# Transformer block on eight cores: gates as rows, single-tile counts and a new order of work

## The chip, the cores and the metric

One Trainium2 chip, eight cores. Each core computes one of the eight sequences of the batch; there is no traffic between the cores. The metric is the device time of the slowest core in microseconds (us), shown before as the median of three runs. A trace comes from one profiled execution, on its slowest core; "the span" is the time from that core's first to its last instruction, and the time of an execution is somewhat longer.

## The reference

For each sequence x of 1024 tokens by 128 features, cut to what matters:

```python
mod = (silu(c) @ wmod).reshape(6, 128)          # per sequence
sa, ca, ga, sb, cb, gb = mod
ga = (2 * (ga >= 0) - 1) * max(abs(ga), 0.25)   # gb likewise
h = layernorm(x) * (1 + ca) + sa
q, k, v = h @ Wq.T + bq, h @ Wk.T + bk, h @ Wv.T + bv
x = x + ga * (softmax(causal(q @ k.T) / sqrt(128)) @ v)
h = layernorm(x) * (1 + cb) + sb
y = square(relu(h @ W_fc.T)) @ W_proj.T         # 128 -> 512 -> 128
x = x + gb * spikes(y) / 5     # five steps of a leaky integrator with reset; counts from 0 to 5
```

The count of spikes depends on y alone, so both kernels compare y with five thresholds worked out beforehand and add up the comparisons.

## The kernel before, in words

The 1024 tokens are eight tiles of 128, and two tiles make a chunk (four chunks). Everything stays in SBUF; the engines run five hand-written instruction lists, which wait for each other by semaphores. Nothing is scheduled at build time: the order in the text of each engine's block is the order of execution.

*Names of the steps.* TensorE's work is a list of steps, named by tuples: ("M",) the product of the query and key weights; ("MODA",) and ("MODB",) the modulation columns; ("QBIAS",) the query bias; ("VALUE",) the value weight times a diagonal of the first gate; ("ROWS",) three rows copied to all partitions (bias, second gate, its inverse); ("T1", c) the transposes of a normalised chunk; ("Q", c) the projection of a chunk of keys; ("V", c) its values; the scores of tile t, ("S", t) in the new kernel; ("PT", t, h) the transposes of four blocks of probabilities; ("A", t) attention of tile t; ("T2", c) transposes after the second norm; ("FC", c, u) half of the first feed-forward product of a chunk; ("DN", o) the second product. `WORK_ORDER` (L117) lists all but the scores, and each takes a bank of PSUM: the scores have four of the eight banks for themselves, the other steps go round the other four (`place`, L130), and the second products take over score banks at the end.

*Precision.* Where float32 accuracy is wanted, operands are split into a high and a low part and three products are added (`three`, L302). ScalarE makes the high part of a key (L637), a whole copy (L640), and POOL the low part (L1041); ScalarE makes the high part of a query (L653), VectorE its low part (L825).

*Start.* SyncE loads x of chunk 0, the bias and c columns, the modulation weights in two parts, the other chunks of x, and the weights; ScalarE loads the query and key weights (L271 to L287, L698). VectorE takes layer norm statistics of a chunk (L804 to L811), POOL the power -1/2 (L1024), and ScalarE or VectorE normalises (L647, L820). VectorE ends the silu of c (L761 to L765). The modulation comes out of TensorE as columns, one value on each partition. The gates are clamped on columns (L779 to L785), made into diagonals (L792, L794), and TensorE brings them into the value weight (L398) and into rows (L406 to L409). Products of constants (L352, L358) fill TensorE in between.

*Middle.* Scores of a tile (L439, mask L442), negated maximum on VectorE (L830), exponential on ScalarE (L659), transposes (L448), copies on either engine, attention (L471), residual on VectorE (L856), second norm (L804, L865), transposes (L479), split h (L679, L681 on ScalarE, L1047 on POOL), first product (L304 to L306), relu (L687), squares on ScalarE or VectorE (L694, L886).

*End.* POOL begins the count of a tile as x divided by the scaled gate (L1063), VectorE adds five comparisons to it (L879), in a part of one or two tiles (`PARTS`, L75: seven parts, one of two tiles), and POOL, or VectorE for the last part, multiplies by the gate (L1070, L898). SyncE stores each part (L276).

```python
    PARTS = [[0, 1], [1, 1], [2, 2], [4, 1], [5, 1], [6, 1], [7, 1]]
...
            def value_weight():
...
                pe.wait_ge(gate_step, 7)
                mm(dst[:, 0:D], wv_sb[:, :], diag_ga[:, :], start=True, stop=True).then_inc(work_ready, 1)
...
            statistics1(2)
            normalise1(1)
            modulation_b()
            m_low_part()
            gate_diagonals()
```

## Time and profile before

| what | value |
|---|---|
| median of three runs | 58.05 us (57.83 to 58.2) |
| profiled execution | 57.85 us |
| its span, slowest core (core 2) | 56.1 us (cores: 55.1 to 56.1) |
| TensorE busy | 50.1 us, 89% of the span |
| VectorE busy | 39.3 us, 70% |
| ScalarE busy | 31.1 us, 55% |
| POOL busy | 24.3 us, 43% |
| granted TensorE clock | 1.000 on core 2; median 1.000 on its die, 0.984 on the other |
| loaded and stored | 1.64 MB read, 0.52 MB written |

In the traces PE is TensorE, PEld its weight loads, DVE VectorE, ACT ScalarE, POOL GpSimd, SP SyncE; "SPq" and "ACTq" are the engines' DMA-issuing instructions. A row of the timeline gives start, duration, engine, line of the kernel, operation, what is written and what is read, the count, and in brackets the idle time before it with what ended it. A busy TensorE is not TensorE at its peak. One float32 product of 128x128 appears as two matrix instructions.

### The profile page before, as it was taken

The page shows a single profiled execution, that of the slowest core. Times are in us where ns is not written, and L with a number is a line of the kernel's source. Part 1 is how long each engine was busy: PE and PEld are TensorE (multiplying, and loading weights), DVE is VectorE, ACT ScalarE, POOL GpSimd, SP SyncE. Part 2 cuts the span into 40 slices and gives each one's busy share as a digit, 9 for nine tenths or more (in the row PEclk, how much of TensorE's full clock was granted, in tenths as well). Part 3 has the DMA queues.
Part 4 walks back from the last instruction along what each step waited for, and adds up shares of the span by engine and source line. Part 5 has one row for each costly group of instructions (what it writes and reads, how often), then busy time and mean ns, then how long its engine had stood idle before and what let it go on. Part 6 is the DMA issues. An engine that isn't in the chain of part 4 may idle for free.

```text
span 56.1 us, 1188 instructions; the slowest of 8 cores (55.1 to 56.1 us)
## 1 busy us (share of the span) xinstructions
PE 50.1 (89%) x377; PEld 43.9 (78%) x378; DVE 39.3 (70%) x145; ACT 31.1 (55%) x71; POOL 24.3 (43%) x50
## 2 busy tenths in 40 slices
PE   4999999998999999999999999999999999996000
PEld 3776666627999879898699999999998999994000
DVE  0008332999682996998985885588699649989950
ACT  1701480877869647936958695307986938800000
POOL 6603340554630899500050045450990699530610
PEclk9999999999999999999999999999999999999999
DMA  0459796100000000000000000000000000221041
GB/s 0 125 123 202 182 235 229 75 0 0 0 0 12 0 0 0 12 0 0 0 0 0 0 12 0 0 0 0 0 0 0 0 6 12 72 69 47 0 140 47
DMA packets 3238, 2.24 MB, mean 40 GB/s; under 512 B 416, under 2 KB 2848, under 8 KB 3232
## 3 DMA queue, kind: packets, MB, share of 16 engines
q1 hardware_dynamic: 3088, 2.03, 13.9%
q10 hardware_dynamic: 144, 0.13, 1.0%
q8 instruction: 3, 0.05, 0.3%
q14 instruction: 3, 0.02, 0.1%
HBM read 1.64 MB, written 0.52 MB: 39 GB/s over the span
## 4 chain that ended last, share of the span: by engine, by line
PE 66%; DVE 13%; DMA 11%; SPq 4%; issue 2%
PE psum L471 14%; DMA x_in<-x 11%; PE psum L503 10%; PE psum L304 8%; PE psum L305 8%; PE psum L306 8%; PE psum L448 7%; DVE spikes L879 7%; PE psum L458 3%; PE psum L479 2%; SPq L271 2%; DVE gate_size L783 1%; PE psum L442 1%; DVE z L820 1%; PE psum L417 1%
## 5 line engine op out<-in xcount | busy, mean ns | idle before, releaser
L879 DVE SCALAR_TENSOR_TENSOR spikes<-psum,spikes 128x128 f32<-128x128 f32 (+1 forms) x35 | 9.0, 302 | 1.6 <-POOL spikes L1063 1.1
L471 PE MATMUL psum<-values,probs_t 128*128 128x128 f32 x72 | 8.9, 276 | 0.0
L471 PEld LDWEIGHTS psum<-values,probs_t 128*128 128x128 f32 x72 | 8.4, 192 | 0.0
L503 PE MATMUL psum<-wproj_sb,act 128*128 128x128 f32 x64 | 7.9, 276 | 0.0
L503 PEld LDWEIGHTS psum<-wproj_sb,act 128*128 128x128 f32 x64 | 7.5, 192 | 0.2 <-issue 0.2
L659 ACT ACTIVATE probs<-psum,neg_max 128x128 f32<-128x128 f32 (+7 forms) x8 | 5.9, 740 | 2.9 <-DVE neg_max L830 2.9
L1035 POOL TENSOR_TENSOR rstd<-var,minus_half 128x2 f32<-128x2 f32 x4 | 3.2, 807 | 9.4 <-DVE var L811 9.4
L804 DVE BATCH_NORM_STATS2 stats<-x_in 128x6 f32<-128x128 f32 x8 | 1.9, 284 | 7.0 <-DMA x_in<-x 7.0
L830 DVE TENSOR_REDUCE neg_max<-psum 128x1 f32<-128x128 f32 (+7 forms) x8 | 5.9, 748 | 0.8 <-PE psum L442 0.8
L358 PE MATMUL psum<-const-bfloat16-1.0 128*128 128x512 bf16 x20 | 5.5, 381 | 0.0
L687 ACT ACTIVATE relu<-psum 128x512 f32<-128x512 f32 x8 | 4.7, 597 | 1.5 <-PE psum L306 1.2
L352 PE MATMUL psum<-const-bfloat16-1.0 128*128 128x256 bf16 x21 | 4.6, 418 | 0.8 <-PEq L1133 0.8
L1047 POOL TENSOR_TENSOR h_l<-h,h_h 128x256 fp32r<-128x256 f32 x4 | 2.9, 730 | 5.2 <-ACT h L681 5.2
L448 PE MATMUL psum<-ident,probs 128*128 128x128 f32 x36 | 4.9, 273 | 0.0
L1024 POOL TENSOR_TENSOR rstd<-var,minus_half 128x2 f32<-128x2 f32 x4 | 2.8, 701 | 4.6 <-DVE var L811 4.6
L304 PE MATMUL psum<-h_h,wfc_h 128*128 128x256 f32 x16 | 4.8, 301 | 0.0
L304 PE MATMUL psum<-key_h,q_h 128*128 128x512 f32 (+2 forms) x12 | 4.7, 388 | 0.0
L352 PEld LDWEIGHTS psum<-const-bfloat16-1.0 128*128 128x128 bf16 x21 | 3.0, 147 | 1.9 <-issue 0.7
L306 PE MATMUL psum<-h_l,wfc_h 128*128 128x256 f32 x16 | 4.5, 279 | 0.0
L305 PE MATMUL psum<-h_h,wfc_l 128*128 128x256 f32 x16 | 4.5, 279 | 0.0
L1070 POOL TENSOR_TENSOR y_out<-spikes,gate_rows 128x128 f32<-128x128 f32 (+1 forms) x6 | 3.0, 498 | 3.4 <-DVE spikes L879 3.4
L666 ACT ACTIVATE probs_t<-psum 128x512 f32<-128x512 f32 (+2 forms) x7 | 3.4, 520 | 1.7 <-PE psum L448 1.5
(110 smaller groups left out, 117.8 us busy)
## 6 DMA issues: line engine op xcount, KB each, us to landing
x_in<-x SPq DMA_DIRECT2D x4, 128.0 KB, 5.3
out<-y_out SPq DMA_DIRECT2D x6, 64.0 KB, 1.5
wmod_sb<-w_mod SPq DMA_DIRECT2D x1, 256.0 KB, 5.1
wfc_sb<-w_fc_t SPq DMA_DIRECT2D x1, 256.0 KB, 6.0
wproj_sb<-w_proj_t SPq DMA_DIRECT2D x1, 256.0 KB, 6.2
wqk_sb<-w_qk ACTq DMA_DIRECT2D x1, 128.0 KB, 2.9
wmod_sb<-w_mod SPq DMA_DIRECT2D x1, 128.0 KB, 4.3
out<-y_out SPq DMA_DIRECT2D x1, 128.0 KB, 1.8
```

The source lines that it names most:

```text
L304: mm(dst, a_h, b_h, start=start, stop=False)
L305: mm(dst, a_l, b_h, start=False, stop=False)
L306: return mm(dst, a_h, b_l, start=False, stop=stop)
L352: mm(scores[:, BLOCKS - 1, 0:2 * P], warm[:, 0:P], warm[:, 0:2 * P], start=True, stop=True)
L358: mm(scores[:, BLOCKS - 1, :], warm[:, 0:P], warm[:, :], start=True, stop=True)
L448: last = nc.tensor.transpose(dst[:, (kt % BLOCKS) * P:(kt % BLOCKS + 1) * P], probs[t][:, kt * P:(kt + 1) * P], ident[:, :])
L471: last = mm(dst[:, 0:D], probs_t[t][:, kt, :], values[:, kt, :], start=kt == 0, stop=kt == t)
L503: last = mm(dst[:, i * P:(i + 1) * P], act2[c][:, j, own], wproj_sb[:, j, :], start=j == 0, stop=j == NF - 1)
L659: nc.scalar.activation(probs[t][:, :], score_bank(t)[:, 0:(t + 1) * P], ACT.Exp, bias=neg_max[:, t:t + 1], accum_out=row_sum[:, t:t + 1])\
L687: nc.scalar.activation(relu[c][:, u * n:(u + 1) * n, :].rearrange("p j t -> p (j t)"), src[:, 0:n * width(c)], ACT.Relu).then_inc(relu_rea ...
L830: v.reduce_max(neg_max[:, t:t + 1], score_bank(t)[:, 0:(t + 1) * P], AX.X, negate=True)\
L879: v.scalar_tensor_tensor(spikes[:, own, :], src, thetas[n], spikes[:, own, :], ALU.is_gt, ALU.add).then_inc(output_step[o], 1)
```

## The change

The new kernel computes the same things with another plan:

- Loads go on two queues: SyncE issues the four chunks of x and the feed-forward weights, ScalarE the query and key weights with the three columns appended, then the modulation weights in three pieces, one of which holds the value weight.
- The gates are no columns any more. The silu column is widened to 128 equal columns, and a product with it ("GA", "GB") yields a gate as a row on all partitions; VectorE makes half the clamped gate from it in three operations of 128x128. The value weight is multiplied by the row on VectorE, elementwise. The bias row ("BROW") is a product with the value weight, gated on VectorE. The second gate's row is scaled on ScalarE, and its inverse is a reciprocal of 128x128 on VectorE.
- One table, STEPS, gives each step of TensorE, the scores included, its bank among all eight. `claim` waits for the readers of the bank's last user.
- The scores of tiles 4 to 7 are two equal halves in two banks.
- The low key part of chunk 0 comes from PSUM on VectorE, and the whole copy of that chunk follows later on ScalarE. One of the squares is taken on VectorE from PSUM, two on POOL.
- Eight parts of one tile each; VectorE multiplies two of them by the gate.
- All five instruction lists are in a new order, with 14 narrow and 11 wide fill products instead of 21 and 21.

```diff
-    PARTS = [[0, 1], [1, 1], [2, 2], [4, 1], [5, 1], [6, 1], [7, 1]]
+    PARTS = [(0, 1), (1, 1), (2, 1), (3, 1), (4, 1), (5, 1), (6, 1), (7, 1)]
...
+    STEPS = {
+        ('M',): 5, ('MODA',): 5, ('T1', 0): 0, ('T1', 1): 5, ('GA',): 4, ('QBIAS',): 3, ('MODB',): 2, ('GB',): 1,
...
+    FILL_BANK = 7
...
             load_x(0)
-            sp.dma_start(columns_sb[:, :], columns).then_inc(columns_loaded, 16)
-            sp.dma_start(wmod_sb[:, 0:2 * D], w_mod[:, 0:2 * D]).then_inc(mod_a_loaded, 16)
             load_x(1)
-            sp.dma_start(wmod_sb[:, 2 * D:], w_mod[:, 2 * D:]).then_inc(mod_b_loaded, 16)
...
+            def claim(*step):
+
+                number = ORDER.index(step)
+                for b in sorted(banks_of(step)):
+                    earlier = [user for user in ORDER[:number] if b in banks_of(user)]
+                    if earlier:
+                        for signal, value in readers(earlier[-1]):
+                            pe.wait_ge(signal, value)
+                return bank(*step)
...
+            def gate_a_rows():
+                dst = claim("GA")
+                pe.wait_ge(silu_wide_ready, 1)
+                pe.wait_ge(gate_v_loaded, 16)
+                mm(dst[:, 0:D], silu_wide[:, :], wga_sb, start=True, stop=True).then_inc(step_done, 1)
...
+            def bias_rows():
+                dst = claim("BROW")
...
+                mm(dst[:, 0:D], shift_wide[:, :], wv_sb, start=True, stop=False)
+                mm(dst[:, 0:D], bv_wide[:, :], ident[:, :], start=False, stop=True).then_inc(step_done, 1)
...
+                    half = keys // 2
+                    halves = score_halves(t)
+                    for i in range(2):
+                        part = slice(i * half, (i + 1) * half)
+                        three(halves[:, i, :], q_h[:, own], q_l[:, own], key_h[:, part], key_l[:, part], stop=i == 0)
...
+            load_qk()
+            load_mod_a()
+            load_gate_v()
+            load_mod_b()
...
+            def half_gate_a():
+                dve.wait_ge(*done("GA"))
+                v.tensor_scalar(sign_a[:, :], bank("GA")[:, 0:D], 0.0, 0.5, ALU.is_ge, ALU.subtract).then_inc(gate_a_step, 1)
+                dve.wait_ge(gate_a_step, 1)
+                v.scalar_tensor_tensor(size_a[:, :], bank("GA")[:, 0:D], 2.0, sign_a[:, :], ALU.mult, ALU.mult)\
+                    .then_inc(gate_a_step, 1)
+                dve.wait_ge(gate_a_step, 2)
+                v.scalar_tensor_tensor(gate_a[:, :], size_a[:, :], GATE_MIN, sign_a[:, :], ALU.max, ALU.mult)\
+                    .then_inc(gate_a_step, 1)
...
+                v.scalar_tensor_tensor(wv_ga[:, :], wv_sb, 2.0, gate_a[:, :], ALU.mult, ALU.mult).then_inc(value_weight_ready, 1)
...
+            def invert_gate_row():
+                dve.wait_ge(gate_row_ready, 1)
+                v.reciprocal(inverse_row[:, :], gate_row[:, :]).then_inc(inverse_ready, 1)
...
+                v.scalar_tensor_tensor(key_l[:, cols(c)], bank("T1", c)[:, 0:PAIR], scale_a[:, 0:1], plain(key_h[:, cols(c)]),
+                                       ALU.mult, ALU.subtract).then_inc(key_low[c], 1)
```

The order of VectorE at the start, ahead of the first key projection; before (from the statistics of x's third chunk on: `diag_ga` is what the value weight waits for):

```order
L811 TENSOR_SCALAR var1<-mv1 128x2
L820 TENSOR_SCALAR z1<-x_in,mv1,rstd1 128x128 x2
L776 TENSOR_SCALAR scale_ab<-psum 128x1
L777 COPY shift_ab<-psum 128x1
L779 TENSOR_SCALAR gate_sign<-psum 128x2
L780 TENSOR_SCALAR gate_size<-psum 128x2
L781 TENSOR_SCALAR gate_negated<-psum 128x2
L783 TENSOR_TENSOR gate_size<-gate_size,gate_negated 128x2
L785 SCALAR_TENSOR_TENSOR gate_ab<-gate_sign,gate_size 128x2
L798 TENSOR_TENSOR m_l<-m_sb,m_h 128x128
L792 TENSOR_SCALAR diag_gb<-ident,gate_ab 128x128
L794 TENSOR_SCALAR diag_ga<-ident,gate_ab 128x128
```

and in the new kernel (from the silu column on, which now follows the statistics of x's second chunk):

```order
L739 TENSOR_SCALAR silu_sum<-silu_den 128x1
L741 RECIPROCAL silu_rec<-silu_sum 128x1
L744 TENSOR_TENSOR silu<-qk_sb,silu_rec 128x1
L760 SCALAR_TENSOR_TENSOR m_l<-psum,m_h 128x128
L816 TENSOR_SCALAR z1<-x_in,mv1,rstd1 128x128 x2
L748 TENSOR_SCALAR scale_a<-psum 128x1
L749 COPY shift_a<-psum 128x1
L802 BN_STATS stats1<-x_in 128x6 x2
L805 BN_AGGR mv1<-stats1 128x2 x2
L807 TENSOR_SCALAR var1<-mv1 128x2
L822 SCALAR_TENSOR_TENSOR key_l<-psum,scale_a,key_h 128x256
L765 TENSOR_SCALAR sign_a<-psum 128x128
```

The silu moved behind the second statistics, the first low key part came in, and the gates moved behind it.

TensorE around the first key projection (`key_h,m_h` and the two products after it); before:

```order
L417 MATMUL psum<-ident,z 128x128 x2
L358 MATMUL psum<-const-bfloat16-1.0 128x512 x5
L398 MATMUL psum<-diag_ga,wv_sb 128x128
L304 MATMUL psum<-key_h,m_h 128x256
L305 MATMUL psum<-key_h,m_l 128x256
L306 MATMUL psum<-key_l,m_h 128x256
L358 MATMUL psum<-const-bfloat16-1.0 128x512
L417 MATMUL psum<-ident,z 128x128 x2
L458 MATMUL psum<-wv_ga,key 128x128 x2
L406 MATMUL psum<-wv_ga,shift_wide 128x128
```

and in the new kernel:

```order
L334 MATMUL psum<-silu,mod_b_sb 128x1
L346 MATMUL psum<-mod_b_sb,silu_wide 128x128
L256 MATMUL psum<-key_h,m_h 128x256
L257 MATMUL psum<-key_l,m_h 128x256
L258 MATMUL psum<-key_h,m_l 128x256
L363 MATMUL psum<-gate_v_sb,shift_wide 128x128
L364 MATMUL psum<-ident,bv_wide 128x128
L256 MATMUL psum<-key_h,m_h 128x256
L257 MATMUL psum<-key_l,m_h 128x256
L258 MATMUL psum<-key_h,m_l 128x256
L371 MATMUL psum<-ident,z 128x128 x2
L389 MATMUL psum<-wv_ga,key 128x128 x4
```

The product with the gate's diagonal is gone from ahead of the first key projection; the values come behind the second one.

VectorE at the end; before:

```order
L865 TENSOR_SCALAR z<-x,mv,rstd 128x128 x2
L886 TENSOR_TENSOR act<-relu 128x512 x2
L879 SCALAR_TENSOR_TENSOR spikes<-psum,spikes 128x128 x20
L879 SCALAR_TENSOR_TENSOR spikes<-psum,spikes 128x256 x3
L879 SCALAR_TENSOR_TENSOR spikes<-psum,spikes 128x128
```

and in the new kernel:

```order
L867 TENSOR_SCALAR z<-x,mv,rstd 128x128 x2
L883 TENSOR_SCALAR relu<-psum 128x512
L890 SCALAR_TENSOR_TENSOR act<-psum,relu 128x512
L903 SCALAR_TENSOR_TENSOR spikes<-psum,spikes 128x128 x39
L910 TENSOR_TENSOR y_out<-spikes,gate_row 128x128
L903 SCALAR_TENSOR_TENSOR spikes<-psum,spikes 128x128
L910 TENSOR_TENSOR y_out<-spikes,gate_row 128x128
```

The counts of two tiles at once are gone, a second gate multiplication came to VectorE, and squares from SBUF gave way to one from PSUM.

## Rows read from the trace of the kernel before

**Rows 1.** Windows of core 2: stretch, length, busy us of each engine, clock, DMA, GB/s.

```profile
core 2: us, PE busy (x) PEld busy (x) DVE busy (x) ACT busy (x) POOL busy (x), PEclk, DMA share, GB/s
4.00:13.00 9.00, 8.53 (x51) 5.41 (x50) 5.67 (x34) 4.48 (x15) 3.78 (x7) 1.00 0.57 145
13.00:28.00 15.00, 15.00 (x112) 13.16 (x112) 12.42 (x39) 11.08 (x29) 6.38 (x9) 1.00 0.01 2
...
38.00:51.40 13.40, 13.31 (x115) 12.96 (x114) 11.27 (x38) 8.79 (x16) 7.65 (x15) 1.00 0.07 21
```

**Rows 2.** The chain of waits in order of time: start, duration, what.

```profile
1.22 0.46 SPq L279
...
3.19 6.22 DMA x_in<-x
...
12.78 0.46 PE psum L398 x2
13.24 0.12 PE psum L304
...
18.90 0.45 PE psum L458 x4
...
20.04 0.07 PE psum L442
...
50.82 0.88 DVE spikes L879 x4
```

**Rows 3.** Timeline of VectorE, 4 to 15 us.

```profile
4.28 0.49 DVE L804 BATCH_NORM_STATS2 stats<-x_in 128x6 f32<-128x128 f32 x2 [4.28 <-DMA x_in<-x]
...
5.01 0.17 DVE L811 TENSOR_SCALAR var<-mv 128x2 f32<-128x2 f32 x1
...
5.47 0.16 DVE L765 TENSOR_TENSOR silu<-columns_sb,silu_den 128x1 f32<-128x1 f32 x1
6.54 0.49 DVE L804 BATCH_NORM_STATS2 stats<-x_in 128x6 f32<-128x128 f32 x2 [0.91 <-DMA x_in<-x]
...
10.25 0.60 DVE L820 TENSOR_SCALAR z<-x_in,mv,rstd 128x128 f32<-128x128 f32 x2
...
10.83 0.15 DVE L777 COPY shift_ab<-psum 128x1 f32<-128x1 f32 x1
...
14.28 0.48 DVE L825 SCALAR_TENSOR_TENSOR q_l<-psum,q_bias,q_h 128x256 fp32r<-128x256 f32 x1
```

**Rows 4.** Timeline, TensorE's first modulation columns and its last products.

```profile
6.16 0.58 PE L362 MATMUL psum<-silu,wmod_sb 128*128 128x1 f32 x4
...
47.58 3.73 PE L503 MATMUL psum<-wproj_sb,act 128*128 128x128 f32 x32
```

**Rows 5.** Timeline of VectorE, 45.5 to 56 us.

```profile
45.58 8.22 DVE L879 SCALAR_TENSOR_TENSOR spikes<-psum,spikes 128x128 f32<-128x128 f32 x31 [1.14 <-POOL spikes L1063]
53.83 0.29 DVE L898 TENSOR_TENSOR y_out<-spikes,gate_rows 128x128 f32<-128x128 f32 x1
```

**Rows 6.** Loads by tensor: x_in (four), then wmod_sb (two).

```profile
DMA to landing us min/median/max: 3.5/5.3/6.2
...
DMA to landing us min/median/max: 4.3/4.7/5.1
```

**Rows 7.** Groups by shape: count, busy us, mean ns, idle before and releaser.

```profile
L1024 POOL TENSOR_TENSOR rstd<-var,minus_half 128x2 f32<-128x2 f32 x4 | 2.8, 701 | 4.6 <-DVE var L811 4.6
...
L849 DVE RECIPROCAL row_rec<-row_sum 128x1 f32<-128x1 f32 x8 | 1.3, 156 | 0.6 <-ACT probs L659 0.5
...
L830 DVE TENSOR_REDUCE neg_max<-psum 128x1 f32<-128x768 f32 x1 | 0.9, 940 | 0.0
L659 ACT ACTIVATE probs<-psum,neg_max 128x768 f32<-128x768 f32 x1 | 0.9, 902 | 1.1 <-DVE neg_max L830 1.1
...
L763 DVE RECIPROCAL silu_den<-silu_rec 128x1 f32<-128x1 f32 x1 | 0.2, 165 | 0.0
...
L761 DVE TENSOR_SCALAR silu_rec<-silu_den 128x1 f32<-128x1 f32 x1 | 0.1, 147 | 0.0
```

**Rows 8.** Timeline of ScalarE, its first high key part.

```profile
9.76 0.47 ACT L637 ACTIVATE key_h<-psum,scale_ab 128x256 fp32r<-128x256 f32 x1 [1.48 <-PE psum L417]
```

More of the change, by code:

```diff
@@ L250, in plain, with done, bank, score_halves @@
             return ap.bitcast(F32)
[L252 to L266 removed]
+        def done(*step):
+            return step_done, ORDER.index(step) + 1
+        def bank(*step):
+            return psum[:, STEPS[step], :]
+        def score_halves(t):
+            first = STEPS[("S", t)]
+            return psum[:, first:first + 2, 0:(t + 1) * P // 2]
+        def blocks(t, h):
+            return range(h * BLOCKS, min(h * BLOCKS + BLOCKS, t + 1))
         @block.sync
@@ L310, in bank_reader, with banks_of, readers @@
+            def banks_of(step):
+                first = STEPS[step]
+                return {first, first + 1} if step[0] == "S" and step[1] >= BLOCKS else {first}
+            def readers(step):
                 kind, rest = step[0], step[1:]
+                i = rest[0] if rest else None
+                if kind == "M":
+                    return [(m_copied, 1), (m_low, 1)]
                 if kind == "MODA":
-                    return mod_step, 2
+                    return [(mod_a_step, 2)]
@@ L354, in keep_busy @@
             def keep_busy(n):
                 for _ in range(n):
[L358 to L363 removed]
+                    mm(psum[:, FILL_BANK, :], warm[:, 0:P], warm[:, :], start=True, stop=True)
@@ new lines, in query, with value_rows @@
+                pe.wait_ge(key_low[c], 1)
+                three(dst[:, 0:PAIR], m_h[:, :], m_l[:, :], key_h[:, cols(c)], key_l[:, cols(c)])\
+                    .then_inc(step_done, 1)
+            def value_rows(c):
+                dst = claim("V", c)
+                pe.wait_ge(value_weight_ready, 1)
+                pe.wait_ge(key_ready[c], 1)
+                for i, t in enumerate(tiles(c)):
+                    last = mm(dst[:, i * P:(i + 1) * P], key[:, t * P:(t + 1) * P], wv_ga[:, :], start=True, stop=True)
+                last.then_inc(step_done, 1)
@@ L614, in inverse_diagonal @@
[L614 to L628 removed]
+            fn = nc.scalar.activation
@@ new lines, in copy_probs, with normalise2 @@
+            def copy_probs(t, h):
+                act.wait_ge(*done("PT", t, h))
+                own = blocks(t, h)
+                fn(probs_t[t][:, own.start:own.stop, :].rearrange("p k q -> p (k q)"), bank("PT", t, h)[:, 0:len(own) * P],
+                   ACT.Copy).then_inc(p_copied[PT_SLOTS.index((t, h))], 1)
+            def normalise2(c):
+                act.wait_ge(back2_step[c], 2)
+                for t in tiles(c):
+                    act.wait_ge(x1_step[t], 2)
+                    fn(z2[:, t, :], x1[:, t, :], ACT.Identity, bias=back2[:, t:t + 1], scale=rstd2[:, t:t + 1])\
+                        .then_inc(z2_ready[c], 1)
```

1111 lines of the change are left out of this document (557 added, 554 removed), and 16 rows, old and new, of tables (STEPS, WORK_ORDER).

## The prediction

> **What bounds the kernel now.** I read the windows first: they say which engine is full in which stretch. From 13 to 28 us and again from 38 to 51.4 us TensorE is busy in all or nearly all of the time, at a granted clock of 1.00, while VectorE has 12.42 of 15 us and 11.27 of 13.4 us [rows 1]. So the middle is a queue of matrix products without a hole, and a gain can only come from starting it earlier, from shortening it, or from what follows it. The chain of waits tells what stands ahead of it: it goes back through the value weight's product at 12.78 us and the key projection at 13.24 us to VectorE and, behind that, to a load of x that lands at 3.19 + 6.22 = 9.41 us [rows 2]. The timeline of VectorE explains that: the statistics of tokens 512 to 767 stand in its queue ahead of the gates, so the gates, and with them the product that TensorE does before the first key projection, wait for that load. x tiles 0 and 1 were there at 4.28 us, tiles 2 and 3 at 6.54 us [rows 3]. TensorE's last products run from 47.58 us for 3.73 us, to 51.31 us [rows 4]. VectorE then still counts spikes: a row of 31 from 45.58 us lasts 8.22 us, and the last gate multiplication ends at 53.83 + 0.29 = 54.12 us [rows 5]. The span of 56.1 us ends 2.0 us later, with the last store. The execution took 57.85 us, so 1.75 us lie outside the span; it is 0.2 us under the median of 58.05 us.
>
> So there are three pieces: what comes before 13.24 us, 38.1 us of products, and 2.8 us of VectorE behind them.
>
> **The start, step by step.** In the new kernel the gates are off the way to the first key projection, ("Q", 0). What is left on it begins with x tiles 2 and 3, whose statistics now stand ahead of the silu column. When do they land? Their transfer moves from fourth to second place in SyncE's queue, since the columns and the modulation weights move to ScalarE's. The two ends from the rows: a transfer of x takes 3.5 us at best and 5.3 us in the median, and the modulation weights took 4.3 us or more [rows 6]; issued second, at about 1.2 us [rows 2], this gives 4.7 to 6.5 us. I take 6.0, near what the modulation weights needed from about the same place in the queue. The Trainium skill, DMA: Bandwidth & Descriptors, section Issuing engines are not separate DMA queues, says that transfers started from several engines share the same 16 DMA engines, and that only time to initiate is saved. By that rule the new place helps only as far as fewer bytes lie ahead; x and the weights still share, and the landing would stay near 6.5 us, the first rival below.
>
> From 6.0 us: statistics of two tiles 0.9 us (4.28 to 5.18 [rows 3]), to 6.9. The silu column ends 0.45 us behind a variance [rows 3], at 7.35; four modulation instructions on TensorE 0.58 us [rows 4], to 7.95. Beside that POOL takes 0.70 us for the power [rows 7] and VectorE 0.6 us for two normalised tiles [rows 3], to 8.25; the scale and shift columns end at 8.45. The statistics of tiles 4 and 5 follow, to 9.35; their load, third in its queue, has until 8.45 us, and one issue of 0.46 us later [rows 2], 1.7 + 6.2 (the longest landing [rows 6]) is 7.9, so it is covered. ScalarE widens the shift (about 0.3, an estimate from its 0.47 for twice the width [rows 8]) and makes the first high key part by 9.25. VectorE makes the low part in 0.48 us (the row of the equal low part of the queries [rows 3]), by 9.85. ("Q", 0) starts at 9.9 instead of 13.24 us.
>
> Not all of these 3.3 us stay. VectorE then has, in this order, three half-gate operations (0.29 each by the 128x128 row [rows 5]), statistics, columns, the value weight, the first low query part and the gated bias row: 0.87 + 0.9 + 0.2 + 0.29 + 0.48 + 0.29, to 12.9 us. The first scores share a bank with the bias row and so wait for all of it. TensorE has holes of some 2 us until then. The last pair of tiles is normalised by 13.5, the second low query part is there at 14.0. TensorE goes on without a hole: scores 0, transposes, scores 1 and 3, ("Q", 2), ("V", 2), scores 2, to 16.35 us. In the old kernel the same work, with ("V", 3) at 0.45 us and one transpose at a quarter of that, 0.11 us, besides, is done at 20.11 us [rows 2].
>
> **The middle.** The old kernel needs 51.31 - 20.11 = 31.2 us for what is left. The new one has the 0.56 us besides, and saves 0.17 us where the scores of tile 4 no longer pad their second part from 128 to 256 columns (half of 0.12 us, three times [rows 2]): 31.6 us, to 47.95 if nothing waits. Two waits I expect. Scores 7 take the two banks of scores 5, whose maximum (0.94 us) queues behind that of scores 4 and whose exponential takes 0.90 us [rows 7]: 0.45 us. The second is ahead of ("T2", 1): VectorE now takes a reciprocal of 128x128 there. No row shows one. At 128x1 a reciprocal takes 156 or 165 ns where an addition takes 147 [rows 7]; bounds are 0.29 us, if it runs like other operations, and 128 x 18 ns + 0.15 = 2.45 us. I take 9 ns an element from the row with eight samples: 1.3 us, and 0.5 us of it seen by TensorE, as the rest falls where VectorE would wait anyway. With 0.25 us for smaller hand-overs TensorE ends at 49.15 us.
>
> What pays for the rest: eight banks in one table let any step take any bank, at the price of waits on the last reader, as in the two above. The gate rows as products with a widened silu column and the bias row (0.9 us of products) run in the holes before 12.9 us, where the old kernel had fill products. The old kernel's row product stood inside the dense part. If the holes closed, these 0.9 us would be seen. More copies move to ScalarE, which was busy 11.08 of 15 us in the softmax stretch [rows 1]; cost nothing as long as its exponentials wait for VectorE, up to 1 us if not. The order of the three products of a split pair changes no count.
>
> **The end.** Thresholds of single tiles: 40 operations instead of 30 single and 5 double. Run alternately on two tiles they follow at 0.22 us (four in 0.88 us [rows 2]). Behind TensorE's last product come eight thresholds and two gate multiplications, 2.2 us: 51.4. Counted from the other side: the last squaring on VectorE ends about 41.9, and 42 operations at 0.22 us with 0.3 us for the dependent ones give 51.4 as well. So neither engine has room there, but VectorE ends 2.7 us earlier than at 54.12. With 2.0 us for the store and 1.75 us outside: 55.15, say **55.2 us**, 2.65 us under the profiled execution and 2.85 under the median.
>
> **The rivals.**
> *The loads come no earlier.* x tiles 2 and 3 land at 6.54 us as now [rows 3]. For it speaks that the same bytes use the same DMA engines, against it that the transfer is issued a microsecond sooner. Price: 0.5 us, so 55.7 us.
>
> *The softmax stretch becomes a queue of hand-overs.* VectorE is at 12.42 of 15 us there [rows 1], and three half-gate operations, a value copy and a low part enter between the maxima. If each of the five later scores waits 0.4 us for a maximum, 2 us are given back: 57.2 us. Against it: larger copies of transposed probabilities leave VectorE.
>
> *Slower: the second load is late.* With two queues drawn at once, tiles 2 and 3 could land at the 9.41 us at which the third pair lands now [rows 2]. Everything to the first scores hangs on it one for one, since its statistics stand ahead of the silu column: 3.4 us, so 58.6 us. It decides from a landing at 8.9 us on; there the median is reached. Against it: transfers second in line took 4.3 us from issue [rows 6].
>
> *Slower: TensorE loses its clock.* From 4 to 13 us the old kernel is busy 8.53 of 9 us at granted clock 1.00 [rows 1], with 20 wide fill products; the new one has 11 there and about as much hole as work between 7 and 14 us. At the lower of the two levels, 1.2 GHz, the some 6 us of products up to scores 2 double, and the holes take up 2.3 us: 3.7 us more, 58.9 us. It decides once 5.2 of these 6 us run slow (5.2 less 2.3 is the distance to the median). Against it: no window of this core shows a fall. The Trainium skill, TensorE: Matmul & The Clock Gate, section HAM oscillation, names gaps in the matmul stream as what lets the clock fall; it stands for this rival and not for the sum.
>
> **How the numbers follow.** The forecast has a chance of 0.56, the loads that come no earlier 0.14, the hand-overs 0.14, the late load 0.05, the clock 0.05; 0.06 is for more than forecast (tiles 2 and 3 at 4.7 us: 53.9 us). The unknown costs alone reach from 55.2 - 1.3 (load) - 0.4 (reciprocal) = 53.5 to 55.2 + 0.5 + 1.2 + 0.5 = 57.4. The range, 53.3 to 57.4 us, holds these and most of the hand-overs. A measurement of this kernel tells about 1% from no change, which is 57.47 and 58.63 us. Faster: forecast, no earlier loads, more than forecast, and most of the hand-overs, 0.86. Within: the rest of the hand-overs and the mild ends of the slower cases, 0.07. Slower: 0.07.
>
> **What would show it.** Right: the first key projection at about 10 us, no VectorE operation of a gate between x's third load and it; first scores near 13 us; TensorE holes before 13 us and hardly any from 16 us on; its last product near 49 us and the last gate multiplication near 51.4 us. Wrong at the start: the statistics of tiles 2 and 3 waiting for x beyond 6.5 us, or a granted clock below 1.00. Wrong in the middle: TensorE waiting for maxima, exponentials or a reciprocal by more than 1.5 us in all. Wrong at the end: more than 2.5 us between TensorE's last product and VectorE's last operation.

## The result, and the profile after

The changed kernel takes 55.59 us (median of 4 runs, 55.0 to 56.5), the kernel before, beside it, 58.1 us: a ratio of 0.954 (0.947 to 0.961). The forecast was 55.2 us with a range of 53.3 to 57.4. The profiled execution took 55.46 us; its slowest core, core 0, has a span of 53.6 us, so 1.86 us lie outside. Medians here and below are of all executions, ratios only of those in the faster of the two states that a program on eight cores shows; the variant "silu first" had a single one of these, and so has no ratio.

The windows, same stretches as [rows 1]:

```profile
core 0: us, PE busy (x) PEld busy (x) DVE busy (x) ACT busy (x) POOL busy (x), PEclk, DMA share, GB/s
4.00:13.00 9.00, 6.97 (x46) 5.12 (x46) 7.07 (x36) 6.08 (x20) 3.97 (x9) 1.00 0.44 126
13.00:28.00 15.00, 14.86 (x109) 13.17 (x110) 13.01 (x37) 11.79 (x31) 6.92 (x11) 1.00 0.01 2
38.00:51.40 13.40, 11.37 (x100) 11.18 (x98) 12.65 (x54) 5.49 (x10) 6.33 (x12) 1.00 0.09 26
```

Ahead of 13 us TensorE is less busy (fills went out) and VectorE more. The middle is as full as before. In the last window TensorE runs out of work.

The chain of waits, in order of time, as [rows 2]:

```profile
1.21 5.07 DMA x_in<-x
6.30 0.49 DVE stats L802 x2
...
7.72 0.30 DVE m_l L760
8.11 0.35 PE psum L326 x2
...
9.83 0.48 DVE key_l L822
...
10.87 0.86 DVE gate_a L770
...
12.79 0.48 DVE q_l L828
13.26 0.20 DVE bias_row L791
...
13.71 0.82 DVE z L816
14.66 0.41 PE psum L371 x2
```

The load at its root now ends at 6.28 us, not at 9.41. Behind it VectorE is on the chain to 8.02 us, TensorE from 8.11 to 9.81 us, VectorE again to 14.5 us, and behind that come products of TensorE. The same stretch on TensorE's timeline, with its last products:

```profile
8.11 0.35 PE L326 MATMUL psum<-silu,mod_a_sb 128*128 128x1 f32 x2 [1.40 <-DVE m_l L760]
...
10.67 0.36 PE L256 MATMUL psum<-key_h,m_h 128*128 128x256 f32 x1
...
12.97 1.13 PE L389 MATMUL psum<-wv_ga,key 128*128 128x128 f32 x8 [0.43 <-DVE shift_b L754]
13.85 0.36 PE L256 MATMUL psum<-key_h,q_h 128*128 128x256 f32 x1
...
45.64 3.73 PE L458 MATMUL psum<-wproj_sb,act 128*128 128x128 f32 x32
```

First scores (the last row but one) start at 13.85 us, and TensorE's last product ends at 45.64 + 3.73 = 49.37 us. VectorE behind it, as [rows 5]:

```profile
44.40 6.48 DVE L903 SCALAR_TENSOR_TENSOR spikes<-psum,spikes 128x128 f32<-128x128 f32 x30 [0.21 <-PE psum L458]
50.80 0.28 DVE L910 TENSOR_TENSOR y_out<-spikes,gate_row 128x128 f32<-128x128 f32 x1
51.00 0.28 DVE L903 SCALAR_TENSOR_TENSOR spikes<-psum,spikes 128x128 f32<-128x128 f32 x1
51.32 0.29 DVE L910 TENSOR_TENSOR y_out<-spikes,gate_row 128x128 f32<-128x128 f32 x1
```

The execution splits into five terms without a gap (us). Before, on the profiled core, first scores start at 15.64 us.

| term | before | forecast | after | after less forecast |
|---|---|---|---|---|
| to the first scores | 15.64 | 12.9 | 13.85 | +0.95 |
| first scores to TensorE's last product | 35.67 | 36.25 | 35.52 | -0.73 |
| last product to VectorE's last operation | 2.81 | 2.25 | 2.24 | -0.01 |
| to the end of the span | 1.98 | 2.0 | 1.99 | -0.01 |
| outside the span | 1.75 | 1.75 | 1.86 | +0.11 |
| sum | 57.85 | 55.15 | 55.46 | +0.31 |

So 1.8 of the 2.4 us came from the start and 0.57 from the end, and two of the forecast's terms were off by 0.7 to 1 us in opposite directions: that the sum came within 0.3 us is in part luck.

### The profile page after: what moved, and what is told of

Same layout as the page of the kernel before. It is cut to its first block, busy times and chain, and to the rows that moved or that the text cites. A ratio compares the mean times of both kernels' runs of the same rounds, so it can differ in the third digit from the quotient of the medians.

```text
span 53.6 us, 1220 instructions; the slowest of 8 cores (51.6 to 53.6 us)
## 1 busy us (share of the span) xinstructions
PE 46.3 (86%) x355; PEld 41.4 (77%) x355; DVE 39.5 (74%) x148; ACT 31.8 (59%) x75; POOL 24.1 (45%) x51
## 2 busy tenths in 40 slices
DMA packets 3110, 2.24 MB, mean 42 GB/s; under 512 B 288, under 2 KB 2848, under 8 KB 3104
## 4 chain that ended last, share of the span: by engine, by line
PE 65%; DVE 18%; DMA 9%; issue 2%; SPq 1%; DVEq 0%
PE psum L426 15%; PE psum L458 10%; DMA x_in<-x 9%; PE psum L256 8%; PE psum L258 8%; PE psum L257 8%; PE psum L416 7%; DVE spikes L903 6%; PE psum L389 2%; DVE stats L802 2%; PE psum L433 2%; DVE gate_a L770 2%; PE psum L371 2%; DVE z L816 2%; DVE y_out L910 1%
## 5 line engine op out<-in xcount | busy, mean ns | idle before, releaser
L903 DVE SCALAR_TENSOR_TENSOR spikes<-psum,spikes 128x128 f32<-128x128 f32 x40 | 8.8, 283 | 0.4 <-PE psum L458 0.2
L633 ACT ACTIVATE probs_t<-psum 128x512 f32<-128x512 f32 (+3 forms) x10 | 4.7, 502 | 0.8 <-PE psum L416 0.8
L842 DVE TENSOR_REDUCE neg_max<-psum 128x1 f32<-128x640 f32 (+3 forms) x4 | 4.1, 1022 | 1.3 <-PE psum L409 1.2
L256 PE MATMUL psum<-key_h,q_h 128*128 128x512 f32 (+4 forms) x12 | 4.7, 394 | 0.0
L1049 POOL TENSOR_TENSOR rstd<-var,minus_half 128x2 f32<-128x2 f32 x3 | 2.1, 690 | 5.0 <-DVE var L807 5.0
L627 ACT ACTIVATE probs<-psum,neg_max 128x640 f32<-128x640 f32 (+3 forms) x4 | 3.8, 956 | 0.7 <-DVE neg_max L842 0.6
L258 PE MATMUL psum<-key_h,q_l 128*128 128x512 f32 (+4 forms) x12 | 4.1, 343 | 0.0
L257 PE MATMUL psum<-key_l,q_h 128*128 128x512 f32 (+4 forms) x12 | 4.1, 340 | 0.0
L416 PEld LDWEIGHTS psum<-ident,probs 128*128 128x128 f32 x36 | 4.0, 141 | 0.0
L1087 POOL TENSOR_TENSOR spikes<-x,inverse_row 128x128 f32<-128x128 f32 x8 | 3.6, 460 | 0.2 <-DVE inverse_row L796 0.2
```

The costliest lines, as they stand in the source:

```text
L256: mm(dst, a_h, b_h, start=True, stop=False)
L257: mm(dst, a_h, b_l, start=False, stop=False)
L258: return mm(dst, a_l, b_h, start=False, stop=stop)
L416: last = nc.tensor.transpose(dst[:, i * P:(i + 1) * P], probs[t][:, k * P:(k + 1) * P], ident[:, :])
L627: fn(probs[t][:, :].rearrange("p (h n) -> p h n", h=2), score_halves(t), ACT.Exp, bias=neg_max[:, t:t + 1], accum_out=row_sum[:, t:t + 1]) ...
L633: fn(probs_t[t][:, own.start:own.stop, :].rearrange("p k q -> p (k q)"), bank("PT", t, h)[:, 0:len(own) * P], ACT.Copy).then_inc(p_copied[ ...
```

## The experiments

Ten runs followed, the changed kernel once more and nine variants. Set against the kernel before on the same chip:

| kernel | median us | ratio (interval) |
|---|---|---|
| changed kernel again | 55.26 | 0.956 (0.952 to 0.961) |
| one queue for the loads | 55.95 | 0.958 (0.951 to 0.964) |
| silu first | 55.9 | no ratio; before 58.47 |
| size of the gate in PSUM | 55.89 | 0.954 (0.946 to 0.962) |
| no fills | 58.13 | 0.990 (0.985 to 0.995) |
| pair of tiles last | 56.74 | 0.981 (0.977 to 0.986) |
| silu first, fills | 54.63 | 0.944 (0.940 to 0.947) |
| the same, fills split | 54.37 | 0.941 (0.937 to 0.944) |
| the same, low key part first | 55.20 | 0.953 (0.946 to 0.959) |
| old kernel, gates first | 59.01 | 1.013 (1.005 to 1.022) |

What explains most of them is one time read on every core, that of the first scores (medians and extremes over the eight cores of one profiled execution, from the timeline of TensorE):

| kernel | first scores, median (least to most) | from there to TensorE's end |
|---|---|---|
| before | 15.2 (14.71 to 15.64) | 35.65 to 35.69 |
| after | 12.9 (12.32 to 13.85) | 35.13 to 35.53 |
| changed kernel again | 13.2 (12.21 to 13.38) | 35.13 to 35.56 |
| one queue | 14.0 (13.46 to 14.65) | 35.14 to 35.54 |
| silu first | 12.9 (12.46 to 14.74) | 35.13 to 35.18 |
| size in PSUM | 14.4 (12.46 to 14.91) | 35.12 to 35.22 |
| no fills | 15.6 (14.51 to 16.86) | 35.13 to 35.73 |
| pair of tiles last | 13.1 (12.26 to 14.18) | 35.13 to 35.53 |
| silu first, fills | 12.9 (12.65 to 13.23) | 35.13 to 35.15 |
| fills split | 12.9 (12.65 to 13.12) | 35.14 to 35.18 |
| low key part first | 13.1 (12.98 to 13.61) | 35.20 to 35.23 |
| old, gates first | 15.5 (15.25 to 15.99) | 35.65 to 35.68 |

The right column does not follow the start. In the variants of the changed kernel it takes two values, some 35.15 and some 35.5 us (one core without fills aside, whose clock was still down), and one VectorE operation decides which: where the last normalisation, L816 in the changed kernel, takes 0.6 us it is 35.12 to 35.23, where it takes 1.06 to 1.11 us beside POOL it is 35.50 to 35.56. What else sets the kernels apart lies ahead of the first scores, on the core where they come last.

**One queue for the loads.** The three loads of modulation and gate weights go back from ScalarE's queue to SyncE's, between the chunks of x.

```diff
             load_x(0)
+            sp.dma_start(mod_a_sb[:, :], w_mod_a).then_inc(mod_a_loaded, 16)
             load_x(1)
+            sp.dma_start(gate_v_sb[:, :], w_gate_v).then_inc(gate_v_loaded, 16)
             load_x(2)
+            sp.dma_start(mod_b_sb[:, :], w_mod_b).then_inc(mod_b_loaded, 16)
...
-            load_mod_a()
-            load_gate_v()
-            load_mod_b()
```

> The new kernel, but ScalarE issues only the query and key weights; the three pieces of modulation weights go on SyncE's queue between the chunks of x (x 0, modulation a, x 1, gate and value weight, x 2, modulation b, x 3, feed-forward weights). Theory A (the queues only save time to issue): x tiles 2 and 3 land about half a microsecond later than 6.30 us because they are issued one place later, and the time rises by 0.3 to 0.7 us. Theory B (two queues are drawn side by side, which is what brought the second chunk early): they land at 7.3 us or later and the time rises by 1 us or more. Theory C (the second queue is worth nothing): within 0.2 us.

The statistics of tiles 2 and 3 start at 5.9 to 6.8 us over the cores, against 4.7 to 5.7 in the changed kernel on seven cores and 6.30 on its slowest. Before they started at 6.0 to 7.2. So the new queues do bring these tiles forward, by some 1.0 us (medians of 6.3 and 5.3), and the median of the first scores is 0.7 to 1.1 us later without them (14.0 against 13.2 and 12.9 in the two profiles of the changed kernel). The times say less: 55.95 against 55.59 and 55.26 us on other chips, with ratios whose intervals overlap. The core that is longest in this profile, core 4, has its tiles 2 and 3 among the first (6.01 us); its modulation stands behind nine fill products that took 4.05 us there and 2.13 us on core 0. The shift of the landing is the one of the second theory, the time that of the first. The landing is shown; how much of it reaches the time stays open between 0 and 0.7 us.

**Silu first.** VectorE does silu and the low part of the key-query matrix ahead of the second statistics, and the columns right behind those.

```diff
             statistics1(0)
-            statistics1(1)
             silu_column()
             m_low_part()
-            normalise1(1)
+            statistics1(1)
             columns_a()
+            normalise1(1)
             statistics1(2)
```

> The new kernel, with the silu column and the low part of the query-key product ahead of the statistics of tiles 2 and 3 on VectorE, and the scale and shift columns right behind those statistics. Theory A (the prediction's: everything to the first scores hangs on the landing of tiles 2 and 3 through silu and modulation): the modulation columns come out near 6.7 instead of 8.69 us and the time falls by 1 us or more. Theory B (VectorE's own queue of statistics, low parts and gates sets the first scores, and the modulation only waits beside it): the first low key part comes 0.2 to 0.4 us earlier, and the time falls by 0 to 0.4 us.

On the profiled core the modulation started at 6.31 instead of 8.11 us, and the median time gained nothing. TensorE then found nothing to do for 0.51 us, from 8.95 us on, until the second modulation's weights landed, and from about 11 us on its clock was at half level. Windows of core 2, and of core 4, where it did not fall:

```profile
8.00:11.00 3.00, 2.26 (x17) 2.00 (x17) 1.77 (x8) 1.35 (x4) 0.93 (x3) 1.00 0.43 154
11.00:15.00 4.00, 4.00 (x21) 3.72 (x20) 2.99 (x14) 2.58 (x7) 2.16 (x4) 0.57 0.00 0
```

```profile
8.00:11.00 3.00, 2.45 (x22) 2.42 (x22) 2.86 (x18) 2.48 (x8) 1.84 (x4) 1.00 0.30 99
11.00:15.00 4.00, 4.00 (x35) 3.59 (x34) 3.62 (x13) 3.18 (x8) 2.79 (x4) 1.00 0.00 0
```

The column behind POOL's is the granted clock: 0.57 on core 2 from 11 to 15 us, where TensorE's list advanced by 21 instructions, and 1.00 on core 4, where it advanced by 35. First scores are at 14.74 and 12.46 us, spans 54.1 and 51.8. In this execution the time is that of the core that fell. Five of the six executions have a core with a mean clock of 0.968 or less; the sixth has none below 0.979 and took 54.53 us. On the six cores that did not fall, first scores have a median of 12.85 us, no earlier than in the changed kernel: the earlier modulation by itself did not move them.

**Size of the gate in PSUM.** One VectorE operation of the first gate, L770, took 857 ns where its equals take 290. Its first operand is moved from SBUF to free columns of the bank.

```diff
-                v.scalar_tensor_tensor(size_a[:, :], bank("GA")[:, 0:D], 2.0, sign_a[:, :], ALU.mult, ALU.mult)\
+                v.scalar_tensor_tensor(bank("GA")[:, D:2 * D], bank("GA")[:, 0:D], 2.0, sign_a[:, :], ALU.mult, ALU.mult)\
...
-                v.scalar_tensor_tensor(gate_a[:, :], size_a[:, :], GATE_MIN, sign_a[:, :], ALU.max, ALU.mult)\
+                v.scalar_tensor_tensor(gate_a[:, :], bank("GA")[:, D:2 * D], GATE_MIN, sign_a[:, :], ALU.max, ALU.mult)\
```

> The new kernel, with the size of the first gate written to PSUM (beside the gate, in the same bank) instead of SBUF, so that the third half-gate operation reads one operand from PSUM and one from SBUF; the bank is claimed one operation later. Theory A (that operation took 857 ns instead of 292 because both its inputs came from SBUF while POOL worked): it takes about 0.3 us, everything behind it on VectorE comes 0.5 us earlier, and the time falls by 0.3 to 0.6 us. Theory B (it waits for something else): it still takes over 0.7 us and the time stays within 0.2 us.

In the changed kernel, on core 0, POOL's low key part starts just ahead of it; on core 3 just behind it:

```profile
10.85 0.74 POOL L1064 TENSOR_TENSOR key_l<-key,key_h 128x256 fp32r<-128x256 f32 x1
10.87 0.86 DVE L770 SCALAR_TENSOR_TENSOR gate_a<-size_a,sign_a 128x128 f32<-128x128 f32 x1
```

```profile
9.85 0.30 DVE L770 SCALAR_TENSOR_TENSOR gate_a<-size_a,sign_a 128x128 f32<-128x128 f32 x1
9.96 0.78 POOL L1064 TENSOR_TENSOR key_l<-key,key_h 128x256 fp32r<-128x256 f32 x1
```

Seven of the eight cores are like core 0 (0.85 to 0.87 us), and so in the second profile of the changed kernel. With its operand in PSUM, core 0 of this experiment:

```profile
12.09 0.73 POOL L1064 TENSOR_TENSOR key_l<-key,key_h 128x256 fp32r<-128x256 f32 x1
12.20 0.29 DVE L770 SCALAR_TENSOR_TENSOR gate_a<-psum,sign_a 128x128 f32<-128x128 f32 x1
```

POOL again was first, and the operation takes 0.29 us, as it does on all eight cores. So the 0.57 us were a wait within the operation. With both tensors in SBUF it ended 0.14 to 0.16 us behind POOL's operation on every core of every run where POOL was first, whether POOL had started 0.02 us earlier (0.86 us), 0.10 (0.77, no fills) or 0.21 (0.66, fills split).

The time gained nothing from the cure. On cores 1, 5 and 7 the granted clock fell to 0.57 to 0.61 from 11 to 15 us (first scores at 14.6 to 14.9 us). On cores 0 and 3 (14.61 and 14.17) it reads 1.00; there VectorE waited for the modulation, which stood behind the nine fills. Core 0:

```profile
5.24 4.05 PE L315 MATMUL psum<-const-bfloat16-1.0 128*128 128x512 bf16 x9
9.08 0.42 PE L326 MATMUL psum<-silu,mod_a_sb 128*128 128x1 f32 x2
```

```profile
9.97 0.16 DVE L748 TENSOR_SCALAR scale_a<-psum 128x1 f32<-128x1 f32 x1 [1.81 <-PE psum L327]
```

The same nine fills took 2.13 us on core 0 of the changed kernel. What made them slow at a listed clock of 1.00 no run settles.

**No fills.** The eleven wide fill products ahead of the second transposes are left out; the outputs do not depend on them.

```diff
-            keep_busy(9)
             modulation_a()
-            keep_busy(1)
             t1(0)
-            keep_busy(1)
             t1(1)
```

> The new kernel without its 11 wide fill products on TensorE, so that it does nothing between the query-key product at 4.2 us and the modulation at 8.1 us. Theory A (the start is set by VectorE and the loads): granted clock 1.00, products at the same spacing, time within 0.3 us. Theory B (the fills hold the clock up): key projections and first scores take about twice as long as 0.12 us per product, and the time rises by 1 to 3.5 us.

Windows of its core 2:

```profile
4.00:8.00 4.00, 0.58 (x2) 0.28 (x2) 2.07 (x14) 2.06 (x9) 1.53 (x4) 0.99 0.80 190
8.00:11.00 3.00, 2.61 (x13) 2.45 (x13) 2.30 (x13) 1.48 (x5) 0.93 (x3) 0.50 0.35 130
11.00:15.00 4.00, 4.00 (x20) 4.00 (x20) 3.23 (x15) 2.02 (x6) 1.91 (x4) 0.50 0.00 0
15.00:20.00 5.00, 5.00 (x30) 4.54 (x29) 2.63 (x9) 3.05 (x7) 1.97 (x3) 0.68 0.00 0
```

TensorE is nearly idle from 4 to 8 us and then runs at 1.2 GHz, half level, until past 15 us; first scores come at 16.86 us. The clock fell on four of the eight cores. 58.13 us is 1% from the kernel before (ratio 0.990, where the changed kernel has 0.954): without the fills, close to four fifths of the gain are lost.

**Silu first, fills.** The order of the second experiment with three fill products in TensorE's holes.

```diff
             q_bias_column()
+            keep_busy(2)
             modulation_b()
             gate_b_rows()
+            keep_busy(1)
             query(0)
```

> The order of e2 (silu ahead of the second statistics, scale and shift columns right behind the modulation) plus three wide fill products: two ahead of the second modulation, where TensorE stood 0.4 to 1.0 us, one ahead of the first query projection. In e2 six cores ended at 51.8 to 52.6 us at a clock of 0.98 or more, and two at 53.5 and 54.1 with TensorE at half level until about 15 us; the slowest sets the time. Theory A (the gain of the earlier columns was there and the clock took it back): all cores at 52.6 us or less, time 54.4 us, 1.1 below the changed kernel. Rival B (the earlier columns are worth nothing because tiles 4 and 5 land when they land): 55.5 us, with the cores as far apart as before.

All eight cores hold the clock from 8 to 15 us, none has first scores later than 13.23 us, and the cores end within 0.6 us of each other (52.0 to 52.6): 54.63 us. No core has a mean clock below 0.978 in any of the six executions, where five of six had one at 0.968 or less without these fills: the fills hold the clock, as the first theory has it. The gain against the rerun on the same chip is 0.63 us, not the 1.1 expected, and most of it is not from earlier columns. Between the two profiled executions (54.98 and 54.42 us) the slowest cores differ by 0.15 us at the first scores and by 0.37 us behind them, since L816's operation takes 0.6 us on all eight cores here and 1.07 us on six of eight there. L770's takes 0.30 us on all eight, too. What the new order did for VectorE was to bring both out of POOL's way.

**The same, fills split.**

```diff
-            keep_busy(9)
+            keep_busy(5)
             modulation_a()
-            keep_busy(1)
+            keep_busy(5)
             t1(0)
```

> As e7, and the nine fills ahead of the first modulation split into five ahead of it and five behind it (one of these was there). In e2 silu was done at 5.28 us and the modulation started at 6.3 to 6.8, behind the fills. Theory A (the start is a chain, every step of it counts): modulation at 5.7, columns at 6.2, 0.3 to 0.6 us less than e7. Rival B (behind it stands the landing of tiles 4 and 5 at 7.5 to 9 us, and the second modulation's weights at 9): as e7 within 0.2 us.

The modulation starts at 5.5 to 6.6 us instead of 6.1 to 7.5, but first scores do not come earlier (median 12.9 in both). The rival's number holds. Its reason is seen on four of the eight cores, where the statistics of tiles 4 and 5 wait 0.5 to 0.8 us for x; the second modulation's weights are there when TensorE comes to them, behind two fills. At 54.37 us (54.15 to 54.61) it is the fastest kernel here, 2.2% below the changed kernel by the medians of all runs, 1.6% by the rerun on its own chip, with intervals apart; against the kernel just before it the intervals overlap.

**The same, low key part first.** In VectorE's list the first low key part goes ahead of the statistics of tiles 4 and 5.

```diff
-            statistics1(2)
             key_low_part(0)
+            statistics1(2)
             half_gate_a()
```

> As e8, with the first low key part on VectorE ahead of the statistics of tiles 4 and 5 instead of behind them. In e8 the first query projection starts at 9.84 to 10.59 us. Theory A (TensorE's own queue sets it: the query bias, the second modulation, whose weights land at about 9.4 us, and the second gate row stand ahead of it): first query projection and time as in e8 within 0.2 us. Rival B (the statistics' wait for x sets it): 0.4 to 0.6 us earlier, 54.0 us.

The first query projection starts at 9.65 to 10.55 us, as before the move (9.84 to 10.59), which is the first theory's claim: TensorE's own queue sets it. But the time is 0.8 us longer (on another chip; ratios of 0.953 and 0.941), which neither foresaw. The statistics of tiles 4 and 5, now later, hold up POOL, whose power for them stands ahead of its low key part: that part starts at 10.65 to 11.28 us, against 9.91 to 10.73, and on core 0 the second query projection waits 0.46 us for it.

**The changed kernel again.**

> The changed kernel once more, unaltered, on the chip of the three others, so that they can be set against it: 55.6 us, ratio to the kernel before 0.954 as measured. Theory A (in the changed kernel TensorE is only just busy enough ahead of the first scores): a core or two of the profile below 0.99 of the clock, the others at 1.00, and the lowest cores are the long ones. Rival B (the spread over the cores comes from when x and the weights land): the long cores are not those of the lower clock.

55.26 us. No core fell between 8 and 15 us here; the means below 1.00 come from the last microseconds, when TensorE is done. So the first theory is out for this execution. The rival holds in part: the modulation starts at 6.85 to 7.71 us, on three cores 0.1 us behind VectorE's `m_low_part`, which the landing of x sets (second statistics from 4.58 to 5.78 us over the cores), but on five behind the nine fills, which took 2.70 to 3.33 us there. The longest core, core 7, is one of these five.

**Pair of tiles last.** Tiles 6 and 7 are counted as one part.

```diff
-    PARTS = [(0, 1), (1, 1), (2, 1), (3, 1), (4, 1), (5, 1), (6, 1), (7, 1)]
+    PARTS = [(0, 1), (1, 1), (2, 1), (3, 1), (4, 1), (5, 1), (6, 2)]
```

> The changed kernel with tiles 6 and 7 counted as one part of two tiles at the end, as in the kernel before: one down step of eight products, five thresholds of 256 elements in a row, one gate, one store. Theory A (single tiles pay in the tail, as the prediction took it): behind the last product five dependent thresholds of about 0.42 us and a gate of 0.42, 2.6 us where 2.2 were, and a store twice as large: 0.4 to 0.6 us more, 56.1 us. Rival B (the single-tile counts only trade one tail for another; what is saved behind the last product is lost in more instructions ahead of it): within 0.2 us of the changed kernel.

VectorE and TensorE on core 1:

```profile
47.01 4.61 DVE L901 SCALAR_TENSOR_TENSOR spikes<-psum,spikes 128x128 f32<-128x128 f32 x14
51.66 0.42 DVE L908 TENSOR_TENSOR y_out<-spikes,gate_row 128x256 f32<-128x256 f32 x1
```

```profile
46.82 2.51 PE L457 MATMUL psum<-wproj_sb,act 128*128 128x128 f32 x21
```

VectorE ends at 52.08 us, 2.75 us behind the last product, where the changed kernel has 2.24: 0.51 us, as the first theory worked it out. The span then ends 2.32 us behind VectorE instead of 1.97 in the rerun: the store of two tiles costs 0.35 us more, which that theory had named. The time is 1.5 us above the rerun. On cores 1 and 4 the clock fell to 0.65 from 11 to 15 us in this execution, though nothing ahead of 40 us was changed. That does not explain the rest: two of the six executions have no core with a mean clock below 0.97 and took 56.69 and 56.86 us. Some 0.6 us stay open.

**Old kernel, gates first.** The kernel before with `statistics1(2)` moved behind `invert_gate()`.

```diff
-            statistics1(2)
             normalise1(1)
             modulation_b()
             m_low_part()
             gate_diagonals()
             invert_gate()
+            statistics1(2)
```

> The kernel before with one move: the statistics of tokens 512 to 767 go behind the second half of the modulation, the low part of the key-query matrix, the gate diagonals and the inverse gate on VectorE. Nothing else is changed. Theory A (the start was late because those statistics stood ahead of the gates, as the prediction's first step has it; from the first scores on everything is one row of products of 35.7 us): the diagonal product waits no longer for x but for the modulation's weights, at about 10.5 us instead of 12.78; first scores then wait for the low query part behind the statistics, at 14.3 to 14.8 instead of 15.64: 0.8 to 1.3 us less than the kernel before, 57.0 us. Rival B (the order alone gives nothing, it takes the gates as rows too): first scores and time as before, within 0.3 us. Rival C (TensorE's clock falls in the new holes): slower.

The diagonals were ready at 10.66 us, yet their product started at 12.36 and the first query projection at 13.26 us:

```profile
11.27 1.25 PE L358 MATMUL psum<-const-bfloat16-1.0 128*128 128x512 bf16 x5
12.36 0.38 PE L398 MATMUL psum<-diag_ga,wv_sb 128*128 128x128 f32 x2
13.26 0.36 PE L304 MATMUL psum<-key_h,m_h 128*128 128x256 f32 x1 [0.52 <-POOL key_l L1041]
```

Five fills and a transpose stood ahead in TensorE's queue, and behind them POOL, whose low key part now had to follow a power for the later statistics. Rival B: the order alone gives nothing, and costs 1.3% (0.5 to 2.2). That gates as rows would add the rest is not shown.

## Why the prediction was right, and where it was not

*What bounds it.* The reading of the windows held: a dense row of products, earlier by what the start gives up. The row is 35.1 to 35.6 us in every variant of the changed kernel, but for one core whose clock was down. But the first step, that the gates waited for the third load and the first key projection for the gates, named only the last of several waits. TensorE had been in its own fills until 0.29 us before the diagonal product; and on the profiled core the gates waited for POOL as well as for x, in an operation that takes 0.16 us where POOL is idle:

```profile
11.10 0.72 POOL L1041 TENSOR_TENSOR key_l<-key,key_h 128x256 fp32r<-128x256 f32 x1
```

```profile
11.21 0.63 DVE L783 TENSOR_TENSOR gate_size<-gate_size,gate_negated 128x2 f32<-128x2 f32 x1
```

With the load taken away in the old kernel, the fills held the product to 12.36 us, and POOL's low part, itself later by the move, kept the projection at 13.26 us, against 12.99 before by the same view of the slowest core. So the order of the gates alone does not bring the earlier start. Which of the new kernel's parts do, beyond the two queues and the fills, no run tells.

*Tiles 2 and 3.* Forecast to land at 6.0 us; their statistics started at 6.30 on the profiled core and at 4.7 to 5.7 on the other seven. The rival of no earlier load (6.54) is out by the medians of the cores (6.3 before, 5.3 after); on the profiled core, which sets the time, the gain was 0.24 us. The Trainium skill, DMA: Bandwidth & Descriptors, section Issuing engines are not separate DMA queues, says that transfers started from several engines share the same 16 DMA engines, and that only time to initiate is saved. The run with one queue does not speak against it: it has one issue (0.46 us) and one load more ahead of these tiles, and they came about 1.0 us later.

*From there to the first scores: the step that missed, +0.95 us.* Step by step it stands in the rows. The landing, 0.30. From the landing to the modulation, 1.81 instead of 1.35 us: the modulation shares a bank with the key-query product, whose last reader, `m_low_part`, stands behind silu on VectorE; silu was done at 7.73 us, the modulation started at 8.11. I did not see that wait. From there to the first projection, 2.56 us as forecast (2.55), but not for the reason given: its operand was there at 10.31 us, and TensorE's own queue, the query bias, the second modulation and the gate rows, held it until 10.67; the forecast had TensorE free. From the projection to the first scores, 3.18 instead of 3.0 us. In it TensorE stands 0.43 us until the value weight is there, on VectorE behind the 0.57 us that L770 stood behind POOL, and then does eight value products (0.88 us), alongside VectorE's last operations (to 13.46 us, forecast 12.9). The forecast let the scores start when VectorE's row ended and had each operation there at its price alone.

*Beyond it: the middle, -0.73 us.* Of the 1.2 us of waits that I put behind the first scores not one occurred. Scores 7 did not wait for the maximum and exponential of scores 5. The reciprocal of 128x128 is this row of the groups:

```profile
L796 DVE RECIPROCAL inverse_row<-gate_row 128x128 f32<-128x128 f32 x1 | 0.9, 945 | 0.0
```

945 ns instead of 1.3 us, at 29.05 us, where TensorE goes on without a hole. In place of the waits one loss of 0.37 us stands behind the first scores on some cores: the last normalisation, L816, takes 1.07 us instead of 0.60 beside POOL, and ("T1", 3) waits for it. Core 0:

```profile
13.71 0.73 POOL L1064 TENSOR_TENSOR key_l<-key,key_h 128x256 fp32r<-128x256 f32 x1 [0.29 <-ACT key L605]
```

```profile
13.45 1.07 DVE L816 TENSOR_SCALAR z<-x_in,mv,rstd 128x128 f32<-128x128 f32 x2
```

Cores without it have the 35.13 to 35.15, where the forecast without its waits is 35.05. The two errors are independent: in the two fastest kernels, whose start is no later, no wait came up in the middle either.

*The end.* Eight thresholds and two gates, 2.2 us: measured 2.24, and 2.75 with the pair.

*The rivals.* The softmax hand-overs did not come. The clock rival did not decide the changed kernel, but it is no remote one: by the run without fills the price is 58.13 us, where I gave 58.9, and the same kernel's start with another end fell on two of eight cores. Two of the four executions of the changed kernel, too, have one core at a mean clock of about 0.95, though not as their longest core. The Trainium skill, TensorE: Matmul & The Clock Gate, section HAM oscillation, tells of gaps that let the clock fall; the runs agree, and add that a core of eight is enough. What tells a gap that costs the clock from one that does not is not settled: from 4 to 8 us TensorE had 2.52 us of work on core 0 of the changed kernel, without a fall, and 2.48 and 2.83 us on the two cores that fell with the pair of tiles last. Nor does the length of one gap tell it: core 6 of the changed kernel stood 0.82 us ahead of the second modulation and did not fall, core 2 of silu first 0.51 us and did.

The forecast of 12.9 us for the first scores is the median over the cores in this profile (13.2 in the rerun's), and the time follows the last of them. That is how a sum made for one core comes out a little short.

## What to carry to other kernels

Before pricing a start as a chain of one engine's operations, walk the other engine's queue through the same stretch, with the last reader of every bank, and price the second-latest wait as well: taking the latest away alone may give nothing. When a change thins out TensorE's work ahead of a dense row, look at the granted clock on every core, and put fills into the holes that the change opens; here three of them held it on every core of six executions. But keep long rows of fills out of the way of a chain's first product: nine of them took 2.13 us on one core and 4.05 on another. Before changing an order on VectorE, see which of its operations then run beside POOL. On several cores the time is that of the core whose loads, fills or clock came off worst, so a step that makes the cores alike counts even where the median stays.

## What the hardware showed that I had not expected

A VectorE operation with both tensors in SBUF took 0.86 instead of 0.30 us when POOL's two-tensor operation had started 0.02 us earlier, and 0.30 when it started ahead of POOL's; with one operand in PSUM it took 0.29 beside POOL. The kernel before had the same wait (L783, 0.63 instead of 0.16 us on three of its cores), and the trace read for the prediction showed it. TensorE could run at half level for 3 to 4 us, from about 11 to 15 us, on one core and not on its neighbour, after gaps ahead of 11 us that both had; on core 2 of silu first the span was 2.3 us longer than on core 4. The reciprocal of a 128x128 tile took 945 ns, a little over 7 ns an element of a row, against 0.28 us for other operations of that size.
